# Decoder layer on one core: one bank wait narrowed, and vector work reordered at both ends of the expert stage

## The diff under test

It has three parts. The second up product waits for the last reader of its own bank (1) and no longer for the last of all vector tiles; that wait stands further down, ahead of the first transpose into bank 7. The residual and statistics of batch 1 are done ahead of the low part of step 2. At the end, batch 0's statistics move from behind step 32 to behind step 34, and the weighted sum of the group before the last moves from ahead of the last low part to behind it.

```
-            pe.wait_ge(v_free, max(k for k in v_no.values() if V_BANKS[k % 3] == 0) + 1)
+            def last_of(n):
+                return max(k for k in v_no.values() if V_BANKS[k % 3] == n) + 1
+
+            pe.wait_ge(v_free, last_of(0))
             up(0)
             for_vector(v_after_t1[LAST - 1])
-            pe.wait_ge(v_free, len(v_tiles))
+            pe.wait_ge(v_free, last_of(1))
             up(1)
...
             turn_other("o7")
+            pe.wait_ge(v_free, len(v_tiles))
             pe.wait_ge(comb_ready, 1)
...
-                if s == TOTAL - 1:
-                    accumulate(FINAL - 1)
+                if s == 2:
+                    dve.wait_ge(turn_full, full("wo1"))
+                    add_residual(1, turn, of_batch(x1, 1), turn_free, full("wo1"))
                 hidden_low(s)
...
-                if s == 2:
-                    dve.wait_ge(turn_full, full("wo1"))
-                    add_residual(1, turn, of_batch(x1, 1), turn_free, full("wo1"))
                 if s == 3:
                     norm_end(4, 1, x2, x2_ready, of_batch(res, 1))
...
-                if s == THIRD + 4:
+                if s == TOTAL - 2:
                     dve.wait_ge(turn_full, full("fin0"))
                     norm(0, in_tiles(turn))
+            accumulate(FINAL - 1)
             accumulate_end(FINAL - 1)
             accumulate(FINAL)
```

## The computation

```
x = layernorm(x + self_attention(x))            # x: 2 x 256 x 128
x = layernorm(x + cross_attention(x, ctx))      # 16 heads, 512 keys, masked
out = 0
for e in range(8):
    out = out + combine[:, e:e+1] * (gelu(x @ w1[e] + b1[e]) @ w2[e] + b2[e])   # top 2 of 8
shared = gelu(x @ ws1 + bs1) @ ws2 + bs2        # hidden width 512
x = layernorm(x + out + shared)
```

## Where the time went without the edit

| what | value |
|---|---|
| time, median of 3 (lowest to highest) | 149.3 us (149.05 to 149.69) |
| profiled execution, its time and its span | 148.34 us, 146.5 us |
| granted TensorE clock, mean | 0.993 |
| busy: PE / DVE / ACT / POOL | 91% / 76% / 75% / 41% |
| chain that ended last, from 80 us on: PE L1090 / PE L1114 | 35.5% / 30.0% |
| one low part (DVE L1472, 128x512) | 0.69 us |
| a weighted sum of one batch, late steps (DVE L1438, then L1454) | 0.48 and 0.42 us |
| last high part (ACT L610), start and length | 137.71, 0.63 us |
| low part of step 2 (DVE L1472), start and length | 90.57, 0.69 us |

### Its profile

One profiled execution on the slowest core, in us unless ns is written; L12 is line 12 of the kernel. 1 busy time (PEld: TensorE's weight loads), 2 busy tenths in 40 slices (PEclk: granted clock), 3 DMA queues, 4 the chain that ended last, 5 costly groups with the idle time before them and its releaser, 6 DMA issues.

```text
span 146.5 us, 3444 instructions
## 1 busy us (share of the span) xinstructions
PE 133.5 (91%) x1112; PEld 84.9 (58%) x1114; DVE 111.1 (76%) x328; ACT 109.6 (75%) x218; POOL 60.0 (41%) x107
## 2 busy tenths in 40 slices
PE   7997978879999999999989899799999999999940
PEld 6764563424333333334334469799788888899920
DVE  6283779896798888887995275779988878777783
ACT  0525887895979698969869977887898798999700
POOL 8547771174849949694966800201000000000201
PEclk9999999999999999999999999999999999999997
DMA  3970446726220542534231000430035000000002
GB/s 95 254 273 6 137 128 186 211 69 167 61 71 9 145 139 76 145 86 134 72 88 60 2 0 5 156 134 0 0 106 185 2 0 0 0 4 4 0 0 72
DMA packets 10339, 12.02 MB, mean 82 GB/s; under 512 B 2817, under 2 KB 6610, under 8 KB 10322
## 3 DMA queue, kind: packets, MB, share of 16 engines
q1 hardware_dynamic: 9458, 11.73, 27.7%
q10 hardware_dynamic: 864, 0.08, 0.4%
HBM read 10.48 MB, written 1.06 MB: 79 GB/s over the span
## 4 chain that ended last, share of the span: by engine, by line
PE 70%; DVE 8%; issue 8%; DMA 4%; POOL 4%; ACT 2%; SPq 1%; POOLq 1%; DVEq 0%; ACTq 0%
PE bank L1090 16%; PE bank L1114 14%; PE bank L965 11%; PE bank L942 6%; PE bank L950 6%; PE bank L921 4%; DMA region_p<-ctx_w 4%; PE bank L799 4%; DVE region_j L1311 3%; PE bank L792 2%; POOL rstd L458 2%; PE bank L783 2%; PE bank L983 1%; DVE stats L1246 1%; POOL x L532 1%
## 5 line engine op out<-in xcount | busy, mean ns | idle before, releaser
L1311 DVE CUSTOM_DVE_ANT_0 region_j<-bank,mbias 128x512 bf16<-128x512 f32 x64 | 41.5, 688 | 8.0 <-PE bank L921 7.3
L695 ACT ACTIVATE region_p<-bank 128x512 f32<-128x512 f32 x64 | 34.8, 598 | 7.5 <-PE bank L950 7.0
L1090 PE MATMUL bank<-x_parts,split 128*128 128x256 f32 (+1 forms) x156 | 31.8, 329 | 0.6 <-DVE region_x L1320 0.6
L1114 PE MATMUL bank<-h_parts,split 128*128 128x256 f32 (+1 forms) x156 | 31.1, 325 | 0.6 <-DVE h_parts L1472 0.6
L458 POOL TENSOR_TENSOR rstd<-vare,row 128x2 f32<-128x2 f32 x6 | 5.0, 832 | 52.1 <-DVE vare L1257 52.0
L1090 PEld LDWEIGHTS bank<-x_parts,split 128*128 128x128 f32 x156 | 23.7, 189 | 4.0 <-issue 0.8
L1114 PEld LDWEIGHTS bank<-h_parts,split 128*128 128x128 f32 x156 | 23.8, 190 | 3.4 <-DVE h_parts L1472 1.0
L474 POOL TENSOR_TENSOR split<-raw,split 128x512 fp32r<-128x512 f32 x18 | 22.8, 1273 | 1.0 <-ACT split L583 0.7
L965 PE MATMUL bank<-region_p,vx 128*16 128x256 f32 x256 | 19.3, 383 | 0.3
L600 ACT ACTIVATE region_m<-bank,col 128x256 f32<-128x256 f32 (+1 forms) x26 | 13.6, 554 | 3.9 <-PE bank L1090 3.0
L1472 DVE TENSOR_TENSOR h_parts<-region_p,h_parts 128x512 fp32r<-128x512 f32 x18 | 12.4, 689 | 5.0 <-ACT h_parts L610 4.8
(11 more groups left out here) (176 smaller groups left out, 201.0 us busy)
## 6 DMA issues: line engine op xcount, KB each, us to landing
raw<-w SPq DMA_DIRECT2D x18, 256.0 KB, 2.7
region_p<-weights SPq DMA_DIRECT2D x8, 256.0 KB, 3.8
heads<-region_p SPq DMA_DIRECT2D x2, 384.0 KB, 3.2
kx<-heads SPq DMA_DIRECT2D x12, 64.0 KB
region_p<-ctx_w SPq DMA_DIRECT2D x1, 640.0 KB, 6.2
kx<-heads SPq DMA_DIRECT2D x12, 48.0 KB
region_m<-mask SPq DMA_DIRECT2D x1, 512.0 KB, 7.0
region_x<-x_t_w SPq DMA_DIRECT2D x1, 256.0 KB, 2.6
```

Of the source, the lines that this page charges most:

```text
L695: act.activation(pt[:, (2 * r + s) % (2 * GH), 512 * j:512 * j + 512], a_bank(("T", r, j, s))[:, :], ACT.Exp, scale=HEAD_SCALE).then_inc(a ...
L1090: mm = pe.matmul(bank[s % 4][:, cols], lhs[2 * o][:, w], rhs[:, b:b + n, :].rearrange("p b n -> p (b n)"), start=(k == 0), stop=(k == 2))
L1114: mm = pe.matmul(down_bank(g)[:, 0:width], lhs[2 * o + 1][:, (hc + i) * P:(hc + i + 1) * P], rhs[:, s % SLOTS, i * width:(i + 1) * width], ...
L1311: dve.tensor_tensor_reduce(junk[:, n % 4, :], v_bank(("S", r, q, s))[:, :], mbias[:, q, :], 1.0, LOWEST, ALU.add, ALU.max, rowmax[:, 2 * b ...
```

## Expected

From 84 us on the time was taken to be PE's, with three visible stops counting. 0.56 + 0.2 + 0.5 = 1.26 us off 149.3 gave 148.1 us, range 147.5 to 148.9.

## On the chip

Run time went down by 1.4%.

The kernel with the change takes 147.17 us in the median (146.74 to 148.01), against 149.38 us (149.05 to 149.69) for the kernel before: a ratio of 0.9859, 95% interval 0.9811 to 0.9908. The profiled execution took 147.16 us with a span of 145.4 us; before it was 148.34 and 146.5.

A forecast was written before the change was run, and what follows sets the result against it.

The forecast's parts named there:

- first stop: PE ahead of the second up product, waiting for bank 7 though writing bank 1; its 0.56 us would go.
- second stop: PE waiting for the normed batch 1, 0.82 us; residual starting some 0.3 us sooner shrinks it by about 0.2 us.
- the end: PE's third visible stop, 0.57 us: last low part 0.7 us earlier, weighted sum behind it, final sum about 0.5 us earlier.
- the three stops: PE's visible idle times from 84 us on: 0.56, 0.82 and 0.57 us.
- the lead would pass through the values and the first down products: Work behind the second up product moves up by 0.56 us, since its inputs are ready or move too.
- The low part of step 2: On DVE about 1.1 us later, near 92.4; PE wants it at about 92.75, so that just holds.
- The way in which the time was to end above 149: Residual's wait holds DVE, step 2's low part misses its 0.35 us slack, later work queues: about 150.1 us; slower 0.06.

The follow-up runs named there:

- second set of runs: All parts of the change together, timed again in more rounds beside the kernel before: 146.73 us against 148.71 us, ratio 0.9866.

## Review

### Why the prediction was wrong in size and right in its mechanism

The forecast took 1.26 us off the 149.3 us known then, with a range of 147.5 to 148.9. That is 148.04 us, though it wrote 148.1. The kernel took 147.17 us: faster as forecast, but below the range. The traces account for 1.70 us. Of the 0.44 us that the forecast lacked, 0.30 belong to PE's first stop (0.86 instead of 0.56), 0.08 to the second (0.28 instead of 0.2) and 0.03 to the end (0.53 instead of 0.5); the last 0.03 show only when the parts are together (1.70 against 1.67). With 1.70 us the time would be 147.6 to 147.7 us, inside the range. The other 0.5 us, which carry it below the range, are explained by none of the three stops.

The main cause of the outcome is PE's stop ahead of the second up product. It waited until DVE had emptied bank 7, though it writes bank 1. (An up product is a step's first product, written to one of four banks; the final sum is DVE's last weighted sum of batch 1, which ends the stage; a low part is the remainder of a gelu result that DVE works out and a step's second product, the down product, reads last.) With that wait narrowed alone, the distance from the first up product to the final sum fell from 58.19 to 57.33 us, 0.86 us of the 1.70 us that the whole change gives (56.49). The end gave 0.53 us alone and the residual of batch 1 0.28 us alone.

**The first stop was valued at 0.56 us: wrong, this is the term that was mis-sized.** 0.56 us is the idle time that the row before showed, and it is counted from the end of the two transposes (83.47 + 0.38 = 83.85) to the start of the up product (84.40). In the kernel before, the up product starts 0.93 us behind the start of those transposes (84.40 - 83.47), and after the change 0.14 us (84.12 - 83.98). The difference, 0.79 us, is what the stop cost there. A stop costs its idle time and also the overlap with the product ahead, which is lost when PE has to wait: after the change the transposes are drawn to 84.36 (83.98 + 0.38) and the up product starts at 84.12, 0.24 us ahead of that, and 0.56 + 0.24 is about 0.79. Through to the final sum the narrowed wait alone was worth 0.86 us. The other 0.07 us appear behind the transposes of the normed batch 1, where the next up product starts 0.16 us behind them with the narrowed wait (94.00 and 94.16) and 0.23 us before (94.53 and 94.76); the cause of that stays open. The Trainium skill, in "Perfetto Trace Analysis", section "Tensor Engine Instruction (MATMUL, LD_WEIGHTS)", says that the end of a TensorE instruction is estimated from its size and not observed. This trace fits that, as a group of six products is drawn 0.98 us long while the transposes behind it start after 0.82 us (83.16 to 83.98), but it does not show the true end. That the lead would pass through the values and the first down products was right: with the bank wait alone the next stop stayed 0.82 us.

**The second stop was to shrink by about 0.2 us: right in kind, slightly small.** It went from 0.82 to 0.53 us, alone and with the rest. The residual starts as soon as PE has delivered. Behind the first up product that is 7.42 us (90.58 - 83.16) instead of 8.53 (91.18 - 82.65); 0.81 us of that 1.11 is the lead of the first stop (the product that the residual waits for starts 6.70 us behind the first up product instead of 7.51: 89.86 - 83.16 and 90.16 - 82.65), 0.30 us is the move. The forecast had these 0.3 us and then wrote only 0.2 for the stop.

**The low part of step 2 was to come late without stopping PE: right.** It starts 8.76 us behind the first up product instead of 7.92 (91.92 - 83.16 and 90.57 - 82.65), so 0.84 us later where about 1.1 was forecast, and PE shows no idle time in the down product of step 2. The way in which the time was to end above 149, the slack of this low part missed, did not occur.

**The end was to give about 0.5 us: right, in part by luck.** It gave 0.54 us in the whole change (1.70 at the last transposes, 1.16 at the last up product, which stood 53.19 us behind the first and now stands 52.03 us behind it) and 0.53 us alone. The last low part came 0.94 us sooner with the end changed alone, where 0.7 was forecast. The weighted sum that now stands behind it takes 0.48 and 0.42 us on the same engine, and the final sum waits for it: from the last low part to the final sum it is 1.68 us instead of 1.27 (139.65 - 137.97 and 140.84 - 139.57), a loss of 0.41 us where the forecast allowed 0.2. The two misses cancel, and 0.53 us are left. With only the statistics moved, 0.45 us were gained, so the weighted sum's own move is worth 0.08 us.

**What the trace does not account for.** 1.70 us off 149.38 is 147.68 us, and the medians say 147.17. A second set of runs gave a ratio of 0.9866 (0.9821 to 0.9911), and 1.70 us would be 0.9886, inside it. The part ahead of the first up product is the same program in all kernels, and it took from 82.42 to 83.79 us in seven traces; in the second set the lowest run of the changed kernel is 1.74 us below the lowest of before (146.41 and 148.15). The time less the start of the first up product is 65.69 us in the profiled execution before, and 64.00 and 63.99 us in the two with all parts. So 1.70 us is shown, and the remaining 0.5 us of the first medians is read as this spread. That reading is not settled, since the timed runs other than the profiled ones have no traces. The kernel with the bank wait alone has a ratio of 0.9906 (0.9878 to 0.9934), where its trace says 0.9942. And only 2 of the 18 timed runs with the narrowed wait lie over 0.8 us above the lowest run of the same kernel, against 38 of the 74 without it. Whether the narrowed wait also makes a late start of the stage rarer, or the few runs fell that way, stays open.

### What to carry to other kernels

Price a stop on TensorE by the change of the distance from start to start, not by the idle time beside the row: here 0.79 us stood behind 0.56. When an engine reads one counter for several banks, ask at each wait which tile the next write really needs. And where two pieces of work on one serial engine only trade places ahead of the same final piece, the gain is small (0.08 us here); what paid here was to move work out from behind a wait that the engine did not need to make yet (0.45 us).

### What the runs showed of the hardware that was not expected

The part ahead of the stage varies by over a microsecond from run to run, and most of that arises around one early product (L816, the context times its key weights). The timeline of PE in the kernel before, around it:

```profile
7.94 0.68 PE L855 MATMUL bank<-region_x,region_p 128*128 128x128 f32 x4
8.77 1.12 PE L816 MATMUL bank<-region_p 128*128 128x512 f32 x2 [0.15 <-DMA region_p<-ctx_w]
9.73 0.61 PE L864 MATMUL bank<-col,region_p 128*128 128x128 f32 x4
```

The same rows of the run with the residual of batch 1 moved alone, whose program is the same here:

```profile
7.94 1.06 PE L855 MATMUL bank<-region_x,region_p 128*128 128x128 f32 x4
8.87 2.05 PE L816 MATMUL bank<-region_p 128*128 128x512 f32 x2
10.73 0.62 PE L864 MATMUL bank<-col,region_p 128*128 128x128 f32 x4
```

And the last of them in the run with the end changed alone:

```profile
10.50 0.89 PE L864 MATMUL bank<-col,region_p 128*128 128x128 f32 x4
```

The next product (L864) starts at 9.73 in the first and at 10.73 in the second, and the first up product follows at 82.65 and 83.79. The same products take about twice as long early as late: in the kernel before, four of L811 are drawn 1.22 us long at 5.22 and 0.61 us long at 12.76. The two products of L816 take 1.91 us in the chain that ended last of the run with the residual moved, and 0.96 us in that of the last run of all parts together. The place of the step differs from run to run: in the kernel before it falls inside the four products at 7.94 (0.68 us instead of 1.06), in the run with the residual moved it comes behind the start of L816, and in the run with the end changed it falls inside the four of L864 at 10.50 (0.89 us instead of 0.61). PE had been busy without a gap from 0.97 us on, up to L816. The load on the DMA engines does not explain it: between 8 and 9 us their busy share is full in both of the first two runs (1.04), and the products at 7.94 are already faster in one and not in the other.

Read from these durations, TensorE starts at its lower level, 1.2 GHz, and rises to 2.4 GHz somewhere between 8 and 11 us, at another moment in each run. It is read from the durations alone, as the granted clock in the profile's rows reads 1.00 from 0 to 14 us. The Trainium skill, "TensorE: Matmul & The Clock Gate", section "What's actually happening", says that the default state is the throttled one and that activity releases it; the durations agree. Its section "What you observe" gives a run-to-run spread of ±500 ns for that moment. Here it is wider, and the measurement decides: the step is over by 8.62 (7.94 + 0.68) in the kernel before and comes after 10.50 in the run with the end changed, so it lies at least 1.9 us apart. The start of L864 spreads less, over 9.57 to 10.73 us in the seven traces. A difference of half a microsecond in the medians of so few runs is therefore weak evidence of a change further down, while distances inside one trace repeat to about 0.01 us (56.48 and 56.49).
